# Reordered TensorE and ScalarE work in the last stage of a fused attention and gated feed-forward kernel

## The edit

Three places on TensorE and one on ScalarE are reordered; no instruction is added or left out. The gated low-rank input of the first layer is turned ahead of the block's first hidden product, and m = 0 and m = 1 become passes of the common loop, each followed by its low-rank product. The next block's transposes run inside the first down product, between its 16 matmuls on the high part and its 8 on the low part. The next block's routing products run ahead of the third down product instead of the fourth. ScalarE copies the turned gates out ahead of the previous block's exponentials and the rounding of the attention output.

```diff
@@ -906,9 +906,11 @@
                     pe.matmul(ps[:, H_BANK + m % 2, :], bl1_s[:, m * P:(m + 1) * P], zgT1[:, i % 2, :],
                               start=False, stop=True).then_inc(f1_done, 1)
 
-                def down(i, t):
+                def down(i, t, between=None):
                     order = [(0, v, m) for m in range(FC) for v in range(2)] + [(1, 0, m) for m in range(FC)]
                     for e, (u, v, m) in enumerate(order):
+                        if e == 2 * FC and between is not None:
+                            between()
                         if t == 0 and (u, v) != (0, 1):
                             if u == 0:
                                 pe.wait_ge(f1_out, i * 2 * FC + 2 * (m + 1))
@@ -934,14 +936,11 @@
                 turn_x(0)
                 route_in(0)
                 for i in range(NBLK):
-                    hidden(i, 0)
                     turn_gated(0, i, zg1_done, zg1_turned)
-                    hidden(i, 1)
-                    pe.wait_ge(zg1_copied, i + 1)
-                    hidden_low_rank(i, 0)
-                    hidden_low_rank(i, 1)
-                    for m in range(2, FC):
+                    for m in range(FC):
                         hidden(i, m)
+                        if m == 0:
+                            pe.wait_ge(zg1_copied, i + 1)
                         hidden_low_rank(i, m)
                         if m == 2 and i >= 1:
                             turn_gated(1, i - 1, zg2_done, zg2_turned)
@@ -950,13 +949,12 @@
                         if m == 3 and i + 1 < NBLK:
                             project_out(i + 1)
                     until(pe, y_done, i)
-                    down(i, 0)
-                    if i + 1 < NBLK:
-                        turn_x(i + 1)
+                    front = i + 1 < NBLK
+                    down(i, 0, (lambda: turn_x(i + 1)) if front else None)
                     down(i, 1)
+                    if front:
+                        route_in(i + 1)
                     down(i, 2)
-                    if i + 1 < NBLK:
-                        route_in(i + 1)
                     down(i, 3).then_inc(z2_done, 1)
                 turn_gated(1, NBLK - 1, zg2_done, zg2_turned)
                 down_low_rank(NBLK - 1)
@@ -1072,11 +1070,11 @@
                 modulate2(0)
                 exponentials(0, z1_sub, z1_exp)
                 for i in range(NBLK):
+                    gated_in(i)
                     if i >= 1:
                         exponentials(i - 1, z2_sub, z2_exp)
                     if i + 1 < NBLK:
                         o_high(i + 1)
-                    gated_in(i)
                     for m in range(FC):
                         hidden_out(i, m)
                         if m == 2 and i >= 1:
```

## What the kernel has to compute

```python
h = layernorm(x) * (1 + ca) + sa
x = x + ga * attention(h)                     # 16 heads, causal, output projection W_out
h = layernorm(x) * (1 + cb) + sb
x = x + gb * mole(relu(mole(h, W1, b1, A1, B1, R1)), W2, b2, A2, B2, R2)

def mole(x, W, b, A, Bm, Rw):                 # E = 3 experts of rank R = 8
    gates = softmax(einsum('bsd,de->bse', x, Rw))
    z = einsum('bsd,edr->ebsr', x, A)
    zg = z * transpose(gates, (2, 0, 1))[..., None]
    return einsum('bsd,dh->bsh', x, W) + b + (1 / R) * einsum('ebsr,erh->bsh', zg, Bm)
```

## Where the time went without the edit

| what | value |
|---|---|
| time, median of 3 runs | 1347.57 us (1342.74 to 1353.38) |
| profiled execution, its own time | 1346.0 us |
| profiled execution, span | 1344.3 us, mean granted TensorE clock 0.95 |
| TensorE (PE) busy over the span | 1219.6 us, 91% |
| VectorE (DVE) busy | 937.7 us, 70% |
| ScalarE (ACT) busy | 803.9 us, 60% |
| GpSimd (POOL) busy | 176.4 us, 13% |
| chain of waits that ended last | PE 67%, DVE 16%, ACT 8%, issue 4% |

### Its profile

One profiled execution on the slowest core, in us unless ns is written; L12 is line 12 of the kernel. 1 busy time (PEld: TensorE's weight loads), 2 busy tenths in 40 slices (PEclk: granted clock), 3 DMA queues, 4 the chain that ended last, 5 costly groups with the idle time before them and its releaser, 6 DMA issues.

```text
span 1344.3 us, 23667 instructions
## 1 busy us (share of the span) xinstructions
PE 1219.6 (91%) x9456; PEld 709.6 (53%) x9456; DVE 937.7 (70%) x1247; ACT 803.9 (60%) x1616; POOL 176.4 (13%) x149
## 2 busy tenths in 40 slices
PE   6987889999999999999999999999962999999997
PEld 6775333444443444444344444434321888888886
DVE  5867898887788887787887777855203476666653
ACT  4441466777677777677776677777641445445542
POOL 5206500001021000000000000000003123323310
PEclk9997899999999999999999899999865899999998
DMA  5792230120140030031021031000004011112200
GB/s 165 251 297 110 50 62 10 47 60 27 49 121 27 16 90 12 18 93 29 10 76 40 10 87 44 9 9 11 10 24 136 0 53 49 48 41 64 63 17 32
DMA packets 58118, 79.53 MB, mean 59 GB/s; under 512 B 12680, under 2 KB 28752, under 8 KB 58008
## 3 DMA queue, kind: packets, MB, share of 16 engines
q1 hardware_dynamic: 58008, 78.01, 20.1%
HBM read 47.57 MB, written 29.62 MB: 57 GB/s over the span
## 4 chain that ended last, share of the span: by engine, by line
PE 67%; DVE 16%; ACT 8%; issue 4%; DMA 2%; SPq 2%; POOL 0%; ACTq 0%; DVEq 0%; POOLq 0%
PE ps L841 20%; PE ps L823 17%; PE ps L803 8%; PE ps L917 6%; PE ps L375 6%; ACT prob L1022 6%; PE ps L779 5%; DVE mx L1177 4%; DVE hid_lo L1289 4%; DVE xhat L403 2%; DVE stats L393 1%; SPq L437 1%; ACT o_sb L1013 1%; DMA xs<-in_x 1%; DVE x L1243 1%
## 5 line engine op out<-in xcount | busy, mean ns | idle before, releaser
L1022 ACT ACTIVATE prob<-ps 128x512 f32<-128x512 f32 (+3 forms) x1280 | 598.0, 536 | 259.2 <-PE ps L779 135.1
L1177 DVE TENSOR_REDUCE mx<-ps 128x2 f32<-128x1024 f32 (+1 forms) x512 | 592.1, 1188 | 173.6 <-PE ps L803 99.5
L823 PE MATMUL ps<-qst,kst 64*128 64x512 f32 (+3 forms) x1280 | 381.6, 450 | 13.2 <-ACT prob L1022 7.3
L823 PEld LDWEIGHTS ps<-qst,kst 64*128 64x128 f32 x1280 | 175.3, 187 | 324.4 <-ACT prob L1022 282.9
L841 PE MATMUL ps<-prob,vw 128*32 128x512 f32 (+3 forms) x2560 | 307.7, 553 | 9.6 <-ACT o_sb L1013 9.6
L803 PE MATMUL ps<-kst,qst 62*128 62x512 f32 (+3 forms) x1280 | 247.4, 417 | 20.9 <-DVE mx L1177 17.3
L803 PEld LDWEIGHTS ps<-kst,qst 62*128 62x128 f32 x1280 | 125.8, 192 | 63.6 <-DVE mx L1177 55.1
L779 PE MATMUL ps<-mask_kh,eye_h 64*128 64x128 bf16 x1024 | 100.6, 226 | 0.0
L841 PEld LDWEIGHTS ps<-prob,vw 128*32 128x32 f32 x2560 | 51.8, 109 | 74.8 <-ACT prob L1022 41.7
L1289 DVE TENSOR_TENSOR hid_lo<-hidf,hid_hi 128x512 fp32r<-128x512 f32 x64 | 72.8, 1178 | 13.9 <-ACT hid_hi L1066 13.9
L1173 DVE TENSOR_REDUCE mx<-ps 128x4 f32<-128x512 f32 x64 | 59.7, 955 | 21.6 <-PE ps L779 21.5
(11 more groups left out here) (150 smaller groups left out, 1392.3 us busy)
## 6 DMA issues: line engine op xcount, KB each, us to landing
qk_parts<-parts SPq DMA_DIRECT2D x32, 512.0 KB, 5.3
qst<-qk_parts SPq DMA_DIRECT2D x192, 64.0 KB, 2.3
kst<-qk_parts SPq DMA_DIRECT2D x192, 64.0 KB, 2.3
xs<-in_x SPq DMA_DIRECT2D x16, 512.0 KB, 7.6
o_all<-o_sb SPq DMA_DIRECT2D x32, 256.0 KB
o_raw<-o_all SPq DMA_DIRECT2D x16, 256.0 KB
rd<-rden_rows SPq DMA_DIRECT2D x16, 256.0 KB
out<-y SPq DMA_DIRECT2D x8, 512.0 KB, 3.2
```

What stands on the lines that cost most here:

```text
L823: last = pe.matmul(ps[:, banks[par], 0:BLK - skip], kst[g % 2][rows, pair, t * P:(t + 1) * P], qst[g % 2][rows, pair, J * BLK + skip:(J + ...
L1022: act.activation(prob[:, n % P_BUFS, h, 0:width], ps[:, L_BANK + i % L_BUFS, 0:width], ACT.Exp).then_inc(exp_done, 1)
L1177: dve.tensor_reduce(mx[:, u % 2, :, pairs[0], r, cb], ps[:, bank:bank + 2, 0:width], AX, ALU.max).then_inc(max_red, 1)
```

## Expected

TensorE was taken to bound the last stage; seven blocks at 1.2 us and seven fronts at 0.25 us, less 1 us in block 0, gave about 9 us off: 1338.5 us, range 1331 to 1345.

## Measured

Change in run time: +0.83%.

The changed kernel took 1356.94 us (median of 17 executions, 1352.04 to 1367.75) against 1347.57 us (17 executions, 1338.58 to 1354.42): a ratio of 1.0083, 95% interval 1.0059 to 1.0108. It is 9.4 us slower; 9 us less were forecast. The profiled execution took 1355.27 us.

The account below looks back on a forecast made before the run.

Parts of the forecast that it names:

- The wait at a block's start: Third hidden product's 1.1 us wait for ScalarE in each of eight blocks goes; 1.2 us less in blocks 1 to 7.
- The first block: Block 0: nothing covers its gating chain if the turn comes first, which costs about 1 us net.
- VectorE's chain: Through the normalised activations, moves up by the same time, ending near 20.1 us of the block instead of 21.5.
- The slack of the routing products: Routing products had 2 us of slack; next input's low part takes 5.2 us against about 5.0 offered, 0.2 us new waiting.
- The sense of the range: 1331 to 1345 us; chance 0.14 of faster by over 1%, 0.83 of within 1%, 0.03 of slower by over 1%.
- The case in which the time ends on the other side: VectorE's chain stays; transposes stop TensorE 1.5 us mid-product, routing products as much again; with block 0 about 1352 us.

## Looking back

### Why the prediction was wrong

The forecast was 9 us less, and the kernel got 9.4 us slower. Step by step:

The wait at a block's start. It was said that the third hidden product would no longer wait 1.1 us for ScalarE, and that 1.2 us would go. That held: it starts 1.3 us earlier in the block, TensorE reaches the first down product 1.4 us earlier, and in the last block, which prepares no next one, 1.3 us stay gained (28.4 us from its start to the end of its down products before, 27.1 us after). One size in it was off: a hidden product takes 1.4 us (1167.01 to 1168.40 us) and not 1.6 us, which is the time with its low-rank product.

The first block. It was charged 1 us, as nothing covers its gating. The stop is there: TensorE waits 2.3 us for the gated input ahead of the block's first product. But the block wasn't slower: from its first routing product to the start of the second block 44.4 us pass, and 44.9 us did before, with one fall of the clock in each. In both kernels the granted clock is still 0.5 at that place (until about 1052 us before, 1054 us after), and the kernel before runs its first hidden products at that clock from 1046.59 us on, while the kernel after begins them at 1052.50 us. So the cost was cancelled by something that the prediction had no term for.

VectorE's chain. It was said that "VectorE's chain through the normalised activations moves up by the same time, to end near 20.1 us of the block instead of 21.5". **This is the step that failed.** It ends at 21.9 us. The step supposes that VectorE's chain follows TensorE and ScalarE. But the four subtractions in it that make the low parts of the hidden activations (6.6 us) are paced by GpSimd, which runs two products over the same microseconds: one subtraction takes 0.68 us alone and up to 2.9 us beside GpSimd. The new order on ScalarE delays them further: it puts the copy of the gates ahead of the exponential, and VectorE waits 0.72 us for that one instead of 0.28 us. So TensorE came early to a chain that hadn't moved up. ScalarE's square root, which waits for that chain ahead of the seventh hidden part, handed the delay on as two stops of 1.2 and 0.6 us. With GpSimd's products cut to almost nothing in both kernels, the chain ended 18.9 us into the block with the new order and 20.3 us with the old one, the stops in the first down product were 0.2 us, and the change took 1331.26 us down to 1324.21 us, 7.1 of the 9 us forecast; with the products in place it adds 9.4 us. So the main cause of the measured outcome is that GpSimd's products hold VectorE's chain up, and it is shown: without them the same order gains.

The Trainium skill has the rule, in "SBUF — State Buffer", section "SBUF: two separate sides": the pair of ports that VectorE and GpSimd share is locked for a whole instruction by the one that starts first, VectorE's instructions with two inputs in SBUF included. The trace agrees: a subtraction that began just ahead of GpSimd kept its 1.22 us and GpSimd's product took 3.30 us, against 2.36 us in the last block of the kernel before.

The slack of the routing products. They were said to find their input about 0.2 us late. The sum took the last subtraction at 1.71 us; beside GpSimd's product it takes 2.2 to 3.1 us, in four of the seven blocks that prepare a next one, and 1.2 us where they don't meet. In the whole change TensorE mostly came later than the input, because it had already stopped in the first down product; the routing products waited in one block only, 1.1 us. With the transposes and routing products moved and the block's start as before, the input was ready 0.3 us earlier, was asked for 3 us earlier, and the kernel took 1356.80 us against 1349.11 us. That the routing products had 2 us of slack where they stood was seen, and read as time to be had; it was what kept the meeting of VectorE and GpSimd free of cost.

The clock. The prediction had no term for it. Behind the stops TensorE's granted clock fell from 1.0 to 0.5, in 7 places against 3, at 1.7 us each. The mean granted clock of all executions was 0.942, and 0.948 in those of the kernel before in the later comparisons. With the stops filled by matmuls that nothing uses, the falls went back to 3 and the kernel took 3.8 us more than before instead of 9.4 us (ratios of 1.0031, interval 1.0003 to 1.0059, and 1.0083, interval 1.0059 to 1.0108). So the stops bring on most of the added falls. In "TensorE: Matmul & The Clock Gate", section "What's actually happening", the Trainium skill says that the throttled state is the default and that activity releases it; the falls behind the stops agree with that. The three falls of the kernel before don't fit it as plainly: each began after 8 us in which the records show TensorE busy throughout. What brought those on stays open.

What the falls cost is an account from traces and not the result of a run of its own. Where the kernel after takes 37.5 us for a block, with a fall in each, the kernel before takes 35.9 us without a fall and 37.4 us with one, and TensorE's stops in the two differ by 0.2 us only. From the first block's first routing product to the end the profiled executions take 309.4 us after and 302.8 us before, and four falls more make 6.8 us. The other 2.7 us of their difference lie ahead of that product, where the change moves nothing. A second estimate points the same way: over the 55 executions of the kernel before in the later comparisons, the time goes down by about 1.0 us for each 0.001 of mean granted clock, so that 0.942 instead of 0.948 is some 6 us. By this account the loss has two parts: VectorE's chain takes the gain away, and the falls behind the stops make most of the slowdown.

The sense of the range. The case in which the time ends on the other side was named (VectorE's chain doesn't move up) and given 1352 us, but left outside the range, which ended at 1345 us. It came, with the stops in the high part of the first down product and not where it put them, and the time lies 5 us above it. Its sum was wrong too: by its own terms 3.0 us of new stops less 1.2 us gained, in seven blocks, and 1 us more make about 1361 us, not 1352. The rows to weigh it were there: the four subtractions took 6.6 us in one piece, and two of the same kind took 1.3 us later in the block.

The 3.8 us that are left with the stops filled aren't split by a run either. The added matmuls are a good part of it: nine of them take 1.0 us in a block at a place where the kernel without them has a stop in one block of seven, and in the last block, where the others replace no stop, the block takes 31.0 us instead of 29.9 us. A kernel with neither stops nor added matmuls wasn't run.

### What to carry to other kernels

Before an early start is counted as a gain, follow the chain that the *next* wait hangs on and ask what paces each link: an instruction that takes 1.7 us here and 0.65 us there in the same block is paced by a neighbour, and won't move up with its input. Slack in front of an instruction that VectorE and GpSimd prepare together isn't idle time to be collected; if it is taken away, the wait costs itself, and then the clock behind it. When a stop moves from between two products into the middle of a dense run, look at the granted clock just behind it.

### What was not expected of the hardware

VectorE's subtraction of two operands in SBUF (512 float32 elements per partition) took 0.68 us by itself and up to 2.88 us beside a product of GpSimd; the one of 1024 elements took 1.22 and 3.06 us. The cost isn't shared evenly: a subtraction that began 0.2 us ahead of GpSimd's product kept its 1.22 us, and the product took 3.30 us instead of 2.36 us.

Cutting four GpSimd products of 2.4 to 3.3 us, on an engine that is busy 13% of the span, in each block took 18.8 us off the kernel before (1350.02 to 1331.26 us). Part of it is the products' own time on the way to the first block's input.

TensorE stops of 1.1 us at a block's start in the kernel before were followed by no fall of the clock, while 1.2 us and 0.6 us within 2 us of each other, or 1.2 us ahead of the routing products, were followed by one in nearly every block. With the 1.2 and 0.6 us filled, none came there. Where the bound lies wasn't tried.
